# Fewer and interleaved small VectorE steps in an attention stage, turned gate and logit rows, and another order of the front turns

**Profile.** The page is one execution under the profiler, slowest core; times in us unless marked ns, Lnnn a source line. Parts: engine busy times, 40 slices in busy tenths (PEclk is TensorE's granted clock), DMA queues, the critical chain, the costliest instruction groups (busy, mean ns, idle before and its releaser), DMA issues.

```text
span 1879.8 us, 29647 instructions
## 1 busy us (share of the span) xinstructions
PE 1783.9 (95%) x10940; PEld 1565.6 (83%) x10940; DVE 1303.8 (69%) x2954; ACT 1115.7 (59%) x2046; POOL 670.4 (36%) x493
## 2 busy tenths in 40 slices
PE   4999986689999999999999999999999999999997
PEld 3777765588888888888888889888888888888986
DVE  3799988776667665766586658665866686668652
ACT  3668767655656565655565556556655665565553
POOL 1011010225443544353435343544353335343333
PEclk8999997699999999999999999999999999999999
DMA  6365533526554655565556555655565556555544
GB/s 189 100 198 207 187 128 112 151 41 126 99 117 88 126 100 116 93 121 103 113 97 121 98 118 95 119 99 117 102 113 103 112 104 116 100 111 94 98 75 55
DMA packets 175472, 214.50 MB, mean 114 GB/s; under 512 B 18129, under 2 KB 100177, under 8 KB 174305
## 3 DMA queue, kind: packets, MB, share of 16 engines
q0 software_dynamic: 47872, 90.88, 33.1%
q1 hardware_dynamic: 127456, 121.74, 20.6%
HBM read 123.23 MB, written 89.34 MB: 113 GB/s over the span
## 4 chain that ended last, share of the span: by engine, by line
PE 85%; DVE 8%; ACT 3%; issue 2%; DMA 1%; SPq 1%; POOL 0%; POOLq 0%; DVEq 0%; ACTq 0%
PE PS L977 40%; PE PS L946 35%; PE PS L795 2%; PE PS L924 2%; PE PS L786 2%; DVE stats L1386 1%; PE PS L814 1%; DVE decay L1443 1%; PE PS L734 1%; DVE x_lo L1731 1%; DVE stats L1455 1%; DVE xn L1395 1%; DVE x_back L1498 1%; PE PS L748 1%; DVE heads L1493 1%
## 5 line engine op out<-in xcount | busy, mean ns | idle before, releaser
L655 POOL DMA_INDIRECT out_dram<-y_out,slot_row x288 | 478.0, 1660 | 829.4 <-ACT y_out L1296 723.0
L977 PE MATMUL PS<-w_hi,h_lo 128*128 128x512 f32 x2176 | 766.3, 395 | 6.6 <-DVE h_lo L1738 6.6
L946 PE MATMUL PS<-x_hi,w_hi 128*128 128x270 f32 x1792 | 518.8, 290 | 6.1 <-DVE x_lo L1731 4.2
L946 PE MATMUL PS<-x_lo,w_hi 128*128 128x270 f32 x1792 | 516.6, 288 | 0.0
L946 PE MATMUL PS<-x_hi,w_lo 128*128 128x270 f32 x1792 | 516.0, 288 | 0.0
L977 PEld LDWEIGHTS PS<-w_hi,h_lo 128*128 128x128 f32 x2176 | 409.8, 188 | 82.7 <-DVE h_lo L1738 6.1
L977 PE MATMUL PS<-w_lo,h_lo 128*128 128x512 f32 x1152 | 455.1, 395 | 0.0
L946 PEld LDWEIGHTS PS<-x_hi,w_hi 128*128 128x128 f32 x1792 | 338.3, 189 | 29.1 <-issue 4.6
L946 PEld LDWEIGHTS PS<-x_lo,w_hi 128*128 128x128 f32 x1792 | 339.7, 190 | 20.7
L946 PEld LDWEIGHTS PS<-x_hi,w_lo 128*128 128x128 f32 x1792 | 339.3, 189 | 0.0
L977 PEld LDWEIGHTS PS<-w_lo,h_lo 128*128 128x128 f32 x1152 | 217.0, 188 | 28.1
(11 more groups left out here) (192 smaller groups left out, 2208.5 us busy)
## 6 DMA issues: line engine op xcount, KB each, us to landing
w_raw<-in_L_ffn_W_dram SPq DMA_DIRECT2D x128, 256.0 KB, 3.2
w_raw<-in_L_ffn_W_dram SPq DMA_DIRECT2D x64, 512.0 KB, 4.7
x_front<-in_x_dram SPq DMA_DIRECT2D x8, 1024.0 KB, 7.3
vs<-in_ctx_dram SPq DMA_DIRECT2D x32, 256.0 KB, 5.2
maxima<-maxima_rows SPq DMA_DIRECT2D x8, 1024.0 KB, 4.7
x_back<-in_x_dram SPq DMA_DIRECT2D x8, 1024.0 KB, 9.4
out_dram<-x_back SPq DMA_DIRECT2D x8, 1024.0 KB, 6.9
xn_rows<-xn SPq DMA_DIRECT2D x8, 1024.0 KB, 8.2
```

The costliest lines, as they stand in the source:

```text
L655: G.indirect_dma_start(out=out[:, :], out_offset=bass.IndirectOffsetOnAxis(ap=slot_row[0:n, at_rows:at_rows + 1], axis=0), in_=y_out[lanes ...
L946: ins = T.matmul(product_at(k, i), w[:, slot, a, kt * P:(kt + 1) * P], v[:, side, x, kt, :], start=(kt == 0 and n == 0), stop=(kt == 1 and ...
L977: ins = T.matmul(PS[:, YB + u % 2, :], rows, w[:, pair % 4, j, :], start=(i == 0 and n == 0), stop=(i == 3 and n == len(terms) - 1))
```

**Starting point.**

| what | value |
|---|---|
| median of 3 runs | 1878.59 us (1877.45 to 1879.71) |
| the profiled execution | 1881.53 us, its span 1879.8 us |
| mean granted TensorE clock | 0.972 |
| TensorE (PE) busy | 1783.9 us, 95% |
| VectorE (DVE) busy | 1303.8 us, 69% |
| ScalarE (ACT) busy | 1115.7 us, 59% |

**Reference program.**

```python
q = layernorm(x)                                    # k = v = ctx
ig, fg = (concat([q, k, v]) @ w.T + b for each gate)
log_D  = cumsum(log_sigmoid(fg)) differences + ig, causal
m      = max(log_D, axis=-1)
C      = (q @ k.T / sqrt(128)) * exp(log_D - m)
h      = C / (max(abs(sum(C)), exp(-m)) + 1e-6) @ v  # per head
x1     = x + tanh(g_xattn) * (1 + ln_weight) * (h - mean(h)) / sqrt(var(h) + 1e-5)
xn     = layernorm(x1)
top-2 of 8 experts by softmax(xn @ Wg.T), with a capacity of 1075 slots each
out    = x1 + tanh(g_ffn) * sum of weight * (gelu(xn @ W1 + b1) @ W2 + b2)
```

**Patch.** The gate and logit rows are transposed and their four partial rows summed by a VectorE reduction, in place of products with the matrix `fold`; the gate bias comes with ScalarE's copy; `1e-5` comes as ScalarE's bias or is joined with another step; the reciprocal is gone, since the variance is scaled otherwise; the small steps of one computation are put between the instructions of an independent one (`next(parts, None)`); `copy_logits` moves ahead of `second_stats`; turns and copies change places in the slots of TensorE and ScalarE.

```diff
+    def mark(self, ins):
+        self.n += 1
+        ins.then_inc(self.sem, 1)
+        return self.n
+
+    def past(self, mark):
+        self.engine.wait_ge(self.sem, self.turn * self.per_turn + mark)
...
-                    ins = T.matmul(gates_ps[:, t, :], g_rows[:, t * P:(t + 1) * P], fold[:, :], start=True, stop=True)
+                    ins = T.transpose(PS[:, GATE, t * P:(t + 1) * P], g_rows[:, t * P:(t + 1) * P], ident[:, :])
...
-                    ins = T.matmul(logit_ps[:, t, :], logit_rows[:, t * P:(t + 1) * P], fold[:, :], start=True, stop=True)
+                    ins = T.transpose(PS[:, TURN + 1, t * P:(t + 1) * P], logit_rows[:, t * P:(t + 1) * P], ident[:, :])
...
                 when(front, turn_front, 3)
+                when(front, turn_front, 4)
                 when(last, turn_back, 0, spread)
-                when(front, turn_front, 4)
                 when(front, turn_front, 5)
...
-                A.copy(g_rows[:, :], PS[:, GATE, :]).then_inc(gates_copied, 1)
+                A.activation(g_rows[:, :], PS[:, GATE, :], ACT.Identity, bias=bias_col[:, 0:1]).then_inc(gates_copied, 1)
...
-                when(last, copy_back, 0, False)
                 when(front, copy_front, 3)
                 when(front, copy_front, 4)
+                when(last, copy_back, 0, False)
...
                 when(last, copy_back, 2, False)
+                when(back, seed_heads, chain)
                 when(b, exponentials, 1)
-                when(back, seed_heads, chain)
+                when(ahead, seed_front, chain)
                 when(last, copy_back, 3, False)
-                when(ahead, seed_front, chain)
...
+                when(front, softplus, chain)
                 when(last, copy_router)
-                when(front, softplus, chain)
...
+            def newton_parts(kind, b, n, chain):
+
+                v, y, w = (small[kind][:, k, 0:n] for k in (2 if kind == 1 else 1, 3, 4))
+                dve.wait_ge(seed_made[kind], at(b, 1, 1))
+                last = chain.mark(V.scalar_tensor_tensor(w, v, 0.0 if kind == 1 else LN_EPS, y, ALU.add, ALU.mult))
+                yield
+                chain.past(last)
+                last = chain.mark(V.scalar_tensor_tensor(w, w, -0.5, y, ALU.mult, ALU.mult))
+                yield
+                chain.past(last)
+                last = chain.mark(V.scalar_tensor_tensor(y, w, 1.5, y, ALU.add, ALU.mult))
+                yield
+                chain.past(last)
...
             def row_stats(kind, src, chain):
 
+                seen = []
                 for t in range(ST):
-                    ins = V.bn_stats(stats[kind][:, t, :], src[:, t, :])
-                chain(ins)
-                mv = small[kind][:, 0:2, 0:ST].rearrange("p a t -> p t a")
-                for t in range(ST):
-                    ins = V.bn_aggr(mv[:, t, :], stats[kind][:, t, :])
-                chain(ins)
-                V.tensor_scalar(small[kind][:, 2, 0:ST], small[kind][:, 1, 0:ST], LN_EPS, None, ALU.add).then_inc(var_made[kind], 1)
+                    seen.append(chain.mark(V.bn_stats(stats[kind][:, t, :], src[:, t, :])))
+                    if t > 0:
+                        chain.past(seen[t - 1])
+                        V.bn_aggr(mean_and_var(kind)[:, t - 1, :], stats[kind][:, t - 1, :])
+                chain.past(seen[ST - 1])
+                V.bn_aggr(mean_and_var(kind)[:, ST - 1, :], stats[kind][:, ST - 1, :]).then_inc(var_made[kind], 1)
...
-                chain(V.reciprocal(head_plane(5), head_plane(5)))
-                chain(V.tensor_tensor(head_plane(7), head_plane(7), head_plane(5), ALU.mult))
-                chain(V.tensor_tensor(head_plane(7), head_plane(7), head_plane(5), ALU.mult))
-                V.tensor_scalar(head_plane(2), head_plane(7), LN_EPS, None, ALU.add).then_inc(var_made[1], 1)
...
+                last = chain.mark(V.scalar_tensor_tensor(most, most, LN_EPS, most, ALU.mult, ALU.mult))
+                yield
+                chain.past(last)
+                V.tensor_tensor(head_plane(2), var, most, ALU.add).then_inc(var_made[1], 1)
+                yield
+                for _ in newton_parts(1, b, NHT, chain):
+                    yield
+                V.scalar_tensor_tensor(squares, mean, -0.5, head_plane(3), ALU.mult, ALU.mult).then_inc(scales_made, 1)
+
+            def both_stats(back, ahead, chain):
...
+                next(parts, None)
+                dve.wait_ge(x_front_in, at(ahead, 16, 16))
+                seen = []
+                for t in range(ST):
+                    seen.append(chain.mark(V.bn_stats(stats[0][:, t, :], x_front[:, t, :])))
+                    next(parts, None)
+                    if t == 1:
+                        next(parts, None)
+                        next(parts, None)
+                for t in range(ST):
+                    if t == 0:
+                        chain.past(seen[ST - 1])
+                    ins = V.bn_aggr(mean_and_var(0)[:, t, :], stats[0][:, t, :])
+                    if t == 1:
+                        next(parts, None)
+                ins.then_inc(var_made[0], 1)
+                for _ in parts:
+                    pass
...
-                V.tensor_copy(logits[:, 4 * b:4 * b + ST, :], logit_ps).then_inc(logits_copied, 1)
+                V.tensor_reduce(logits[:, 4 * b:4 * b + ST, :], quads(TURN + 1, E), AX.X, ALU.add).then_inc(logits_copied, 1)
...
-                when(back, back_stats, chain)
-                when(ahead, front_stats, chain)
+                both_stats(back, ahead, chain)
...
-                when(back, back_norm, chain)
-                when(b, weigh, 1)
+                front_newton = newton_parts(0, ahead, ST, chain) if there(ahead) else iter(())
+                if there(b):
+                    weigh(b, 1, front_newton)
+                for _ in front_newton:
+                    pass
...
+                when(last, copy_logits)
                 when(back, second_stats, chain)
-                when(last, copy_logits)
...
-                when(b, head_stats, 3)
-                when(back, second_norm, chain)
+                back_newton = newton_parts(2, back, ST, chain) if there(back) else iter(())
+                if there(b):
+                    head_stats(b, 3, back_newton)
+                for _ in back_newton:
+                    pass
+                when(back, second_norm)
```

**Effect.** Faster: a run takes 0.72% less time than it did.

The kernel with the change takes 1865.44 us in the median (1864.39 to 1867.36), the kernel before 1878.9 us in the same series (1877.45 to 1879.71): a ratio of 0.9928, 95% interval 0.9915 to 0.9942, so 11 to 16 us less. The profiled execution has a span of 1863.5 us after 1879.8 us. That of the kernel before took 1881.53 us, 2.6 us more than its median, that of the kernel after 1866.47 us, 1.0 us more than its median; so a difference of the two traces comes out larger than that of the medians.

What follows compares the result with a forecast made beforehand. The prediction took a ring through nearly full TensorE and VectorE to bound the attention slot. At 2.0 us saved over about seven slots, 14 us, plus 1 us in the tail, it gave 1864 us, range 1855 to 1872.

Steps and rivals of the forecast that it cites:

- the main cause: VectorE, middle attention slot: most of 3.73 us of small steps and delay is one chained step waiting for the one before.
- the 2.0 us a slot: Attention slot: saving taken, below the 2.4 us at most from both engines, since new waits would appear at the seams.
- Two nearly full engines, so both must be shortened: Middle attention slot, 32.21 us: TensorE busy 30.18, VectorE 30.59, in a ring through both; shortening one alone gives little.
- VectorE saves 2.5 us a slot: Attention slot: estimated 2.5 us from interleaved small steps and the Newton groups, less a little for longer reductions.
- the small steps around the front statistics: VectorE, attention slot: about half of 3.73 us saved, some 1.9 us, by putting steps between independent instructions.
- the two Newton groups: VectorE, attention slot: a few tenths of a us more saved in each of the two remaining groups.
- TensorE could give back 2.4 us a slot: Attention slot: about 2.4 us from shorter turns of rows and two waits, if both waits go.
- The turned rows: TensorE, attention slot: four passes of 0.60 us replace eight of 0.96 us; two such places save about 0.7 us.
- two waits: TensorE, attention slot: idle 1.01 us for the logits copy and 0.73 us for a ScalarE copy, both counted as removable.
- Seven slots of 2.0 us and 1 us in the tail, 15 us: Attention stage: about seven slots save 14 us, the tail 1 us more; the expert stage does not change.
- The strongest way to slower: Attention slot: seed waits for VectorE, head 1's exponentials, mask and weighting come about 1 us later; 1886 us; slower 0.04.

**Why the prediction was right, and where its sum was not.**

The prediction was 1864 us, within 1855 to 1872, and faster; measured were 1865.44 us after 1878.9 us. The direction and the main cause held. Three terms of the sum did not: VectorE's saving was too small, TensorE's and the 2.0 us a slot were too large. That the total came so close is in part luck: a larger tail and, in the trace, a difference of the clock that the prediction did not have made up for slots that gave less.

**The main cause** is VectorE's shorter list of small steps, partly put between independent instructions. In the middle of the attention stage a slot of 32.20 us was a full load for VectorE: with only the order of turns and copies changed it still took 31.93 us, the chain of waits ran through VectorE for all of it but 0.6 us, and VectorE waited 0.69 us of it. The kernel before with the shorter, interleaved steps alone took 1870.05 us after 1878.15 us (ratio 0.9964, interval 0.9950 to 0.9979), where the whole change took 13.5 us off. With the order of turns and copies alone it took 1875.17 us after 1878.05 us (0.9987, 0.9977 to 0.9997). With TensorE's turned rows alone it took 1877.28 us, no measurable difference. ScalarE's seeds and softplus in their new places came with the steps in every run, so what they bring or cost alone is not shown.

**Two nearly full engines, so both must be shortened.** That step held. With the steps alone the middle slot was 31.72 us, as TensorE then waited 0.73 us for the logits copy and 0.73 us for a ScalarE copy. With the new order as well (and still without the turned rows) it was 30.86 us, with everything 30.63 us. Taking only the order out of the changed kernel cost 0.84 us a slot and gave 1869.99 us. So the order is the second cause, and it is worth in a middle slot 0.27 us without the steps and 0.86 us with them.

**VectorE saves 2.5 us a slot.** Too small, and not what the slot gains. VectorE's slot without its waits for other engines went from 31.51 us (32.20 less 0.69) to 27.71 us (30.63 less 2.92), 3.80 us less. For the small steps around the front statistics, of which the prediction counted 1.9 of 3.73 us as saved, the traces show 1.90 us, and for the two Newton groups, put at a few tenths each, 0.36 us (front, from the weighting of head 1 to the normalised rows) and 0.50 us (with the second statistics). What the sum left out is the residual. Its additions now wait only for their own product, which closes gaps, and a half of it went from 2.98 us (217.23 to 220.21) to 2.42 us (205.95 to 208.37), the other half from 2.82 to some 2.47 us. VectorE's timeline before, then after:

```profile
217.23 1.29 DVE L1493 TENSOR_TENSOR heads<-heads,gvec 128x512 f32<-128x512 f32 x2
218.55 1.73 DVE L1498 TENSOR_TENSOR x_back<-x_back,heads 128x512 f32<-128x512 f32 x2
220.21 0.18 DVE L1411 TENSOR_TENSOR g_pre<-PS,gate_bias 128x32 f32<-128x32 f32 x1
```

```profile
205.95 1.29 DVE L1552 TENSOR_TENSOR heads<-heads,gvec 128x512 f32<-128x512 f32 x2
207.16 1.29 DVE L1558 TENSOR_TENSOR x_back<-x_back,heads 128x512 f32<-128x512 f32 x2
208.37 0.29 DVE L1435 TENSOR_REDUCE g_pre<-PS 128x32 f32<-128x128 f32 x1
```

But 2.23 us came back as waits: VectorE now stands 1.17 us ahead of the weighting of head 1 and 0.53 us ahead of that of head 3, both for GpSimd's mask, and 0.53 us for ScalarE's softplus.

**TensorE could give back 2.4 us a slot.** This step was too large. The turned rows were put at 0.7 us; TensorE's busy time fell by 0.36 us (30.18 to 29.82), and with the turned rows alone left out of the changed kernel the slot was only 0.23 us longer. Its idle time fell by 1.23 us, from 2.03 to 0.80 us, where the prediction had 1.74 us of two waits disappear: the wait of 1.01 us for the logits copy went, in place of the 0.73 us for one ScalarE copy there are 0.33 us for another, 0.30 us for the normalised rows was there before and after, and 0.17 us for the weighting is new. Busy and idle time make up the slot, so the 1.59 us by which these rows are shorter (1.57 us from scan to scan) are 0.36 and 1.23 us, not the 2.0 us that were taken.

**Seven slots of 2.0 us and 1 us in the tail, 15 us.** The sum is 1.5 us above the 13.5 us of the medians. By the starts of the scans of the maxima and the first gather: the first two slots gave 2.9 us, the third 4.1, the next three 1.58 each, the one before last 1.3, and the tail from the last scan to the first gather 2.6 us instead of 1 (98.36 to 95.77 us); the first scan itself came 0.2 us later. That is the 15.4 us of the traces. About 4.3 us of them, in the first three slots, are the clock (below), which the prediction did not have; what is left is about 11 us, an estimate, so 2.0 us a slot was too much. The tail's 2.6 us go with the steps: 94.40 us with the steps alone, 98.17 us with the order alone, 98.63 us with the turned rows alone. Which of the steps it was there is not shown.

**The strongest way to slower** was that ScalarE's seed, now ahead of the exponentials of head 1, waits for VectorE and delays exponentials, mask and weighting. It is there: ScalarE waits 0.53 us for VectorE's variance ahead of the seed, and the exponentials, the mask and the weighting follow it on the chain. But counted from the scan of the maxima the mask of head 1 began after 19.49 us where it was 19.74 us before, so it did not come 1 us later. It kept VectorE, which was ready earlier, waiting for 1.17 us: part of the gain, not more than the gain.

**Interleaved or only fewer?** Both. With the same small steps, each computation in one piece, the kernel took 1870.10 us and its middle slot 31.32 us; 0.88 us of the slot's 1.57 us remain without the interleaving, which brings the other 0.69 us.

**What to carry to other kernels.**

Where two engines are both above nine tenths busy, add up each one's slot without its waits: the longer is the least that another order can reach, and an order that spares the other engine's waits pays mostly after that one is shortened (here 0.27 us a slot without that, 0.86 us with it). Expect part of the saved time back as waits for engines that had slack, here ScalarE and GpSimd, and look in the order of *their* instructions for what now stands in front of the work that is waited for. Putting small dependent steps between independent large ones helped where the engine is on the chain; in front of VectorE's wait for the mask it brought nothing.

**What the runs showed of the hardware.**

**The clock of TensorE.** At the start of the third slot of the kernel before and within it the granted clock fell twice to the lower level of 1.2 GHz: in rows of 1 us it is 0.50 from 92 to 95 us and from 109 to 112 us. Busy times by stretches of 4 us, kernel before:

```profile
88.00:92.00 4.00, 2.66 (x19) 1.89 (x18) 3.88 (x14) 2.64 (x9) 0.45 (x1) 0.98 0.00 0
92.00:96.00 4.00, 4.00 (x23) 3.74 (x24) 2.95 (x4) 2.68 (x7) 1.16 (x1) 0.59 0.01 4
...
104.00:108.00 4.00, 2.24 (x17) 1.67 (x15) 3.93 (x12) 2.13 (x6) 0.77 (x1) 1.00 1.06 342
108.00:112.00 4.00, 3.52 (x18) 3.52 (x19) 3.79 (x18) 2.85 (x6) 0.00 (x0) 0.61 1.01 275
```

The same stretches of the kernel after:

```profile
92.00:96.00 4.00, 3.39 (x18) 2.17 (x17) 3.46 (x8) 1.15 (x3) 1.80 (x1) 1.00 0.53 184
...
108.00:112.00 4.00, 4.00 (x28) 2.21 (x30) 2.83 (x15) 3.97 (x12) 0.63 (x1) 1.00 0.98 358
```

Just ahead of each fall TensorE was busy 2.66 and 2.24 of 4 us. This third slot took 34.56 us (93.02 to 127.58) where the middle ones took 32.20, so what it lost to the clock is about 2.4 us, an estimate from these lengths. The clock fell once more in the first slot, to 0.93 and 0.64 in the stretches from 44 to 52 us.

The kernel with only the order of turns and copies changed shows that the first of these falls need not come with the old instructions. The calls that it moves belong to the batch two before, which does not exist yet ahead of the third slot, so up to the third scan of the maxima it runs the same instructions as the kernel before, with the same wait of TensorE ahead of that scan (1.14 us, 1.13 us before). Yet its clock was 1.00 from 44 to 52 and from 88 to 96 us, and its third scan came at 91.06 us instead of 93.02 us. These 1.96 us and the 2.4 us are the 4.3 us that the profiled execution of the kernel before lost to the clock in the first three slots, an estimate. They are also most of the 5.8 us by which the gather came earlier in the trace with the order alone, whose median is only 2.9 us lower.

In the kernel with the turned rows alone the clock fell in the same three places (0.65 and 0.57 in the third slot). With the old order put back into the changed kernel it fell from 88 to 96 us (0.75 and 0.82), and with each computation's steps in one piece too (0.66 and 0.91). From 44 to 52, from 88 to 96 and from 104 to 112 us it was 1.00 with the steps alone, with the order alone and in the kernel after. One execution of each kernel was profiled, so how often a kernel has these falls, and how much of the medians' 13.5 us they are, is not shown.

**GpSimd's mask and VectorE's residual.** GpSimd in the kernel after (timeline), masks of heads 1, 2 and 3:

```profile
201.52 0.64 POOL L628 TENSOR_SCALAR_AFFINE_SELECT decay<-decay 128x512 f32<-128x512 f32 x1 [6.57 <-ACT decay L1077]
208.37 0.63 POOL L628 TENSOR_SCALAR_AFFINE_SELECT decay<-decay 128x512 f32<-128x512 f32 x1 [6.21 <-ACT decay L1077]
215.44 1.31 POOL L628 TENSOR_SCALAR_AFFINE_SELECT decay<-decay 128x512 f32<-128x512 f32 x1 [6.44 <-ACT decay L1077]
```

VectorE beside the last of them:

```profile
213.79 1.26 DVE L1552 TENSOR_TENSOR heads<-heads,gvec 128x512 f32<-128x512 f32 x2
214.98 1.27 DVE L1558 TENSOR_TENSOR x_back<-x_back,heads 128x512 f32<-128x512 f32 x2
```

The mask of head 3 takes twice as long as the others and ends at 216.75 us, 0.50 us after VectorE's last addition of two SBUF tiles. In the kernel with the steps alone it began under the products of the residual, with both additions still to come, took 2.21 us and ended at 189.44 us, 0.51 us after VectorE's last addition (187.66 plus 1.27 us). With the residual in its old form, with the gap of the chained wait between products and additions, the mask took 1.05 us in the kernel before and 0.74 us with the order alone. Spans on GpSimd are rough in a profile, but VectorE's own wait of 0.53 us for this mask is not.

The Trainium skill describes this in "SBUF — State Buffer", section "SBUF: two separate sides": VectorE and GpSimd share one port pair under an exclusive lock for a whole instruction, which a VectorE instruction with two SBUF inputs takes against a GpSimd one that reads SBUF. The trace agrees: the long masks are those that start under such VectorE instructions, and they end about 0.5 us behind the last of them. So closing the gaps in the residual made the mask of head 3 longer, and VectorE waits for it; an order that keeps the two apart was not tried.
